# The flow convolution from high and low parts in three products, and the softmax's subtraction on GpSimd

## The diff under test

The flow convolution's weights K1 are split on GpSimd, once, into a float32r value and its remainder K1L. ScalarE's copy WT is written as float32r, and VectorE makes its remainder WL = TP - WT, one slot ahead of the convolution, which is now three float32r products summed in CP: K1 x WT, K1L x WT and K1 x WL. The next turn into TP also waits for WL. The softmax's subtraction of the maximum leaves VectorE and goes to GpSimd, at the end of its slot behind a piece and the row copies; VectorE keeps the maximum. The launch also sets a DMA scratch size.

```diff
-        K1 = sb("K1", [P, 2, P])
+        K1 = sb("K1", [P, 2, P], f32r)
+        K1L = sb("K1L", [P, 2, P], f32r)
-        WT = sb("WT", [P, 2, BANK])
+        WT = sb("WT", [P, 2, BANK], f32r)
+        WL = sb("WL", [P, 2, BANK], f32r)
...
+            c.step(nc.gpsimd.tensor_copy(K1[:], K1F))
+            c.step(nc.gpsimd.tensor_tensor(K1L[:], K1F, K1[:].bitcast(f32), ALU.subtract))
...
+                if s in S.soft:
+                    r, b = S.soft[s]
+                    n = S.soft_no[r, b]
+                    e, mx = E[:, n % 2], MX[:, n % 2]
+                    src = by_pixel(LE[:]) if r == 0 else by_pixel(cur(b))
+                    over = shifted(mx, [[CR, 2], [1, CR], [0, FL]])
+                    if n > 2:
+                        pool.wait_ge(rows_done[S.soft_order[n - 3][0]], S.soft_order[n - 3][1] + 1)
+                    pool.wait_ge(max_made, n)
+                    nc.gpsimd.tensor_tensor(by_pixel(e), src, over, ALU.subtract).then_inc(exp_in, 1)
...
+                if s + 1 in S.conv:
+                    n = S.conv_no[S.conv[s + 1]]
+                    dve.wait_ge(wt_made, n)
+                    if n > 2:
+                        dve.wait_ge(conv_made, n - 2)
+                    nc.vector.tensor_tensor(WL[:, n % 2], TP[:], WT[:, n % 2].bitcast(f32), ALU.subtract).then_inc(wl_made, 1)
+
                 b = S.block_at(s, LOGITS_AT)
...
-                    c.step(nc.vector.tensor_reduce(mx.rearrange("p (c h) -> p c h", c=2), src, AXX, ALU.max))
-                    over = shifted(mx, [[CR, 2], [1, CR], [0, FL]])
-                    nc.vector.tensor_tensor(by_pixel(e), src, over, ALU.subtract).then_inc(exp_in, 1)
+                    nc.vector.tensor_reduce(mx.rearrange("p (c h) -> p c h", c=2), src, AXX, ALU.max).then_inc(max_made, 1)
...
-                nc.tensor.matmul(CP[:], K1[:, 1 if tile[0] == "lc" else 0, :], WT[:, n % 2], start=True,
-                                 stop=True).then_inc(conv_made, 1)
+                nc.tensor.matmul(CP[:], K1[:, part], WT[:, n % 2], start=True, stop=False)
+                nc.tensor.matmul(CP[:], K1L[:, part], WT[:, n % 2], start=False, stop=False)
+                pe.wait_ge(wl_made, n)
+                nc.tensor.matmul(CP[:], K1[:, part], WL[:, n % 2], start=False, stop=True).then_inc(conv_made, 1)
...
                     pe.wait_ge(wt_made, n - 1)
+                    pe.wait_ge(wl_made, n - 1)
```

More of the change, by code:

```diff
@@ L269, in program @@
         MT = CBf[0:QPX * PARTS, 2048:2048 + 4 * P].rearrange("p (k m) -> p k m", k=4)
+        K1F = CBf[:, 2560:2560 + 2 * P].rearrange("p (v m) -> p v m", v=2)
         LCf = LC[:].rearrange("p g n -> p (g n)")
@@ L299, in program @@
         wt_made = sem("wt_made")
+        wl_made = sem("wl_made")
         conv_made = sem("conv_made")
@@ L678, in _ @@
             for dst, src in [(VEC[:], vec), (ID[:], ident), (MK, mask), (CW, carver), (WF, wfgr), (WFX, wfx),
-                             (W2P[:], w2p), (K1[:], fuc1), (K2[:], fuc2)]:
+                             (W2P[:], w2p), (K1F, fuc1), (K2[:], fuc2)]:
                 act.dma_start(dst, src).then_inc(weights_loaded, 16)
@@ L959, in _ @@
                     n = S.soft_no[r, b]
-                    e, mx = E[:, n % 2], MX[:, n % 2]
+                    mx = MX[:, n % 2]
                     if r == 0:
@@ L1050, in conv @@
                 n = S.conv_no[tile]
+                part = 1 if tile[0] == "lc" else 0
                 pe.wait_ge(wt_made, n)
@@ L1203 @@
     arrays = {n: np.ascontiguousarray(v) for n, v in {"x": a["x"], **layout(a)}.items()}
-    nc = bacc.Bacc("TRN2", target_bir_lowering=False, num_devices=1)
+    nc = bacc.Bacc("TRN2", target_bir_lowering=False, num_devices=1, dynamic_dma_scratch_size=8192)
     build(nc, {n: v.shape for n, v in arrays.items()}, a["x"].shape[0])
```

## What the kernel has to compute

```python
h = lrelu(bn_eval(conv(terrain, tfp_w1, tfp_b1), bn1_g, bn1_b))
flow_pref_logits = conv(h, tfp_w2, tfp_b2)
cur = flow_pref_logits
for _ in range(3):
    w = softmax(cur, axis=1)
    u = concatenate([w, flow_pref_logits], axis=1)
    d = lrelu(bn_eval(conv(u, fuc_w1, fuc_b1, pad=1), bn2_g, bn2_b))
    cur = cur + conv(d, fuc_w2, fuc_b2)
final_fw = softmax(cur, axis=1)
convergence = sigmoid(calculate_inflow(final_fw))
entropy = -sum(final_fw * log(final_fw + 1e-08), axis=1) / log(8.0)
gully, ridge = split(conv(x, carver_w, carver_b, pad=1), 2, axis=1)
combined = concatenate([x, convergence * gully, entropy * ridge], axis=1)
return x + conv(combined, fusion_w, fusion_b)
```

## Baseline

| engine or group | busy us | share of span or mean |
|---|---|---|
| PE (matmul) | 2992.8 | 94% |
| VectorE (DVE) | 2266.4 | 71% |
| ScalarE (ACT) | 2327.0 | 73% |
| GpSimd (POOL) | 2217.4 | 69% |
| PE flow convolution, L1054, 1024 instructions | 555.3 | 624 ns each |
| DVE maximum of CUR, L969, x192 | 80.7 | 420 ns each |
| DVE subtraction from CUR, L971, x192 | 146.0 | 760 ns each |
| DVE subtraction from LE, L971, x64 | 35.4 | 553 ns each |

### One profiled run, no edit

One profiled execution on the slowest core, in us unless ns is written; L12 is line 12 of the kernel. 1 busy time (PEld: TensorE's weight loads), 2 busy tenths in 40 slices (PEclk: granted clock), 3 DMA queues, 4 the chain that ended last, 5 costly groups with the idle time before them and its releaser, 6 DMA issues.

```text
span 3193.7 us, 46844 instructions
## 1 busy us (share of the span) xinstructions
PE 2992.8 (94%) x13658; PEld 2061.4 (65%) x13658; DVE 2266.4 (71%) x3933; ACT 2327.0 (73%) x3951; POOL 2217.4 (69%) x3264
## 2 busy tenths in 40 slices
PE   1677999999999999999999999999999999999998
PEld 1334666666666666666666666666666666666676
DVE  5134777777777777777777777777777777777776
ACT  1356777778778777777777787777778777877664
POOL 3646777777777778677777777777776566656664
PEclk9799999999999999999999999999999999999999
DMA  5313555555555555555555555555554544554565
GB/s 152 104 52 90 132 135 131 124 131 137 136 120 135 137 130 127 134 131 137 132 130 124 132 137 140 123 133 131 131 116 101 121 102 110 116 117 106 115 140 108
DMA packets 282444, 394.35 MB, mean 123 GB/s; under 512 B 32416, under 2 KB 257296, under 8 KB 257520
## 3 DMA queue, kind: packets, MB, share of 16 engines
q1 hardware_dynamic: 280800, 388.82, 52.3%
q10 hardware_dynamic: 1392, 2.55, 0.3%
HBM read 278.84 MB, written 69.21 MB: 109 GB/s over the span
## 4 chain that ended last, share of the span: by engine, by line
PE 67%; ACT 11%; POOL 9%; issue 5%; DVE 3%; DMA 2%; SPq 2%; ACTq 0%; POOLq 0%; DVEq 0%
PE PP L1118 25%; PE CP L1054 10%; PE PP L1120 8%; PE TP L1100 5%; PE HP L1068 4%; PE PX L1112 3%; PE PP L1122 3%; PE PP L1121 3%; POOL XL L651 2%; ACT XS L767 2%; ACT XL L763 2%; PE HP L1064 1%; ACT SZ L774 1%; PE OP L1084 1%; ACT XH L764 1%
## 5 line engine op out<-in xcount | busy, mean ns | idle before, releaser
L1118 PE MATMUL PP<-XL,WA 128*128 128x512 f32 x4608 | 1167.1, 398 | 0.0
L1118 PEld LDWEIGHTS PP<-XL,WA 128*128 128x128 f32 x4608 | 874.7, 190 | 197.4 <-issue 1.0
L651 POOL TENSOR_TENSOR XL<-XO,XH 64x774 fp32r<-64x774 f32 x384 | 710.7, 1851 | 30.8
L623 POOL TENSOR_TENSOR E<-E,MX 128x256 f32<-128x256 f32 x256 | 162.3, 634 | 713.6 <-DVE MX L909 712.9
L1054 PE MATMUL CP<-WT,K 128*128 128x512 f32 x1024 | 555.3, 624 | 29.0 <-ACT LC L796 22.7
L896 DVE SCALAR_TENSOR_TENSOR T<-PP,cbias,CB 128x512 f32<-128x512 f32 x512 | 380.7, 744 | 273.7 <-PE PP L1122 273.0
L955 DVE TENSOR_TENSOR XO<-PX,SZ 64x512 f32<-64x512 f32 x512 | 350.2, 684 | 264.2 <-ACT SZ L774 258.3
L774 ACT ACTIVATE SZ<-PX 64x512 f32<-64x512 f32 x512 | 304.7, 595 | 296.6 <-DVE PX L899 289.6
L1120 PE MATMUL PP<-XH,WB 128*128 128x512 f32 x1536 | 444.5, 397 | 0.0
L899 DVE SCALAR_TENSOR_TENSOR PX<-PX,VEC,T 128x512 f32<-128x512 f32 x512 | 388.6, 759 | 18.1
L780 ACT ACTIVATE WT<-TP 128x512 f32<-128x512 f32 x512 | 306.3, 598 | 69.8 <-PE TP L1100 58.2
(11 more groups left out here) (150 smaller groups left out, 4476.0 us busy)
## 6 DMA issues: line engine op xcount, KB each, us to landing
CB<-ce_maps SPq DMA_DIRECT2D x256, 512.0 KB, 6.6
XO<-in_x SPq DMA_DIRECT2D x120, 576.0 KB, 5.8
out<-XO SPq DMA_DIRECT2D x128, 512.0 KB, 4.4
XC<-in_x SPq DMA_DIRECT2D x112, 512.0 KB, 3.9
HW<-E SPq DMA_DIRECT2D x512, 56.0 KB, 1.9
HW<-E SPq DMA_DIRECT2D x512, 7.5 KB, 2.0
HL<-LE SPq DMA_DIRECT2D x128, 56.0 KB, 1.9
LC<-in_x SPq DMA_DIRECT2D x5, 1024.0 KB, 15.5
```

The source lines that it names most:

```text
L651: nc.gpsimd.tensor_tensor(XL[0:C, lines], XF[:, lines], XH[0:C, lines].bitcast(f32), ALU.subtract).then_inc(lo_made, 1)
L1118: nc.tensor.matmul(acc[:], WA[:, tap], XL[:, o + dr:o + dr + 2, dc:dc + W], start=(tap == 0), stop=False)
```

## Timing with the edit

New time over old: 1.097, so slower.

The changed kernel takes 3514.28 us (median of 4 runs, 3512.95 to 3516.53) against 3203.47 us (median of 4 runs, 3200.24 to 3205.58): 311 us more, a ratio of 1.097 (95% interval 1.0957 to 1.0983). The forecast was slower, at 3236 us with an upper bound of 3295 us. The direction held; the size was missed almost tenfold.

What follows compares the result with a forecast made beforehand. TensorE was taken to bound the kernel; 0.7 us lost in one slot less about 0.2 us gained elsewhere gave plus 0.5 us per block, plus 32 us over 64 blocks: 3236 us, range 3140 to 3295 us.

Steps and rivals of the forecast that it cites:

- The step that held: One softmax slot: WL waits for WT ending at 1511.82, so the exponential ends at 1515.40 instead of 1513.46.
- this wait: VectorE's WL, about 0.68 us, waits for ScalarE's late WT ahead of the CUR updates, XO and the maximum.
- The margin: Net per block: 0.7 us lost in one slot against about 0.2 us surviving in the others, plus 0.5 us.
- the other seven slots: Rest of each block: 7 x 0.15 = 1.05 us gain offered, only about 0.2 us expected to survive.
- The step that failed: Per block: one slot loses 0.7 us, the other seven keep about 0.2 us of gain, net plus 0.5 us.
- The priced slot: Slot where ScalarE first reads a group and converts a piece: last product ends 1519.91 instead of 1519.20, losing 0.7 us.
- the whole loss that was forecast: Main phase: plus 0.5 us per block over 64 blocks, plus 32 us in all.
- The gain that was offered: TensorE's flow convolutions: three products 0.71 us instead of 0.86, at most 512 x 0.15 = 77 us, about 3128 us.
- GpSimd's 0.63 us on the way to the exponential: Softmax: GpSimd's subtraction between the maximum and the exponential, priced like the multiplication of the same size, 0.63 us.

## Looking back

### Why the prediction had the direction right and the size wrong

**The main cause.** The three-product convolution needs a low part, WL = TP - WT, which VectorE makes. The change put it in the middle of VectorE's in-order program, where it waits for ScalarE's WT, ahead of the CUR and LE updates, XO and the softmax's maximum. VectorE stood idle before WL for 791 us in all, 790.3 us of it waiting for WT. With WL moved behind that work, and the same instructions on every engine, the kernel took 3218.29 us instead of 3514.28, against 3202.74 before: 296 of the 311 us were that place in the order. The idle time before WL fell to 24 us. With the subtraction put back on VectorE as well, the same move took 275 us off (3560.43 to 3285.62 us).

**How the wait becomes time.** Before, VectorE's CUR ran while ScalarE was still on its piece, and XO while ScalarE copied WT. Behind WL they run after WT, one after the other, and ScalarE's exponential follows them. ScalarE takes its next piece only behind that exponential, and the next WT only behind that piece. So VectorE and ScalarE alternate instead of overlapping. The chain that ended last shows it: TensorE's share fell from 67% to 11%, and VectorE and ScalarE have 28% and 26%. TensorE's granted clock is no cause in the main phase: from 800 to 2500 us it was 0.99 of full speed after and 1.00 before. In the first 340 us, where TensorE was busy for 183 us after and 200 us before, it was 0.85 and 0.92; what that is worth there, no run separates.

**The step that held.** The prediction picked this wait and followed it through one slot, from ScalarE's WT to the late exponential and on to the next convolution. It put the exponential's end 8.00 us after the start of that slot's convolution (1515.40 - 1507.40); it came at 1517.30 - 1509.11 = 8.19 us. Before, it was 1513.46 - 1507.40 = 6.06 us. So the direction rests on a mechanism that the runs bear out. The margin was a guess, though: with all of the 1.05 us per block that it offered the other seven slots, the same sum would have come out faster.

**The step that failed.** The prediction let one slot of eight lose 0.7 us and the other seven gain about 0.2 us together: plus 0.5 us per block. Measured, a regular block takes 51.02 us instead of 45.46, plus 5.56 us. The priced slot lost 1.44 us from one PX to the next, twice as much. By the prediction's own measure, from the convolution of one slot to the end of the next one, it put 0.7 us; TensorE's turn behind that next convolution starts at 1522.00 - 1509.11 = 12.89 us instead of 1519.03 - 1507.40 = 11.63, so 1.26 us later. Two other slots lost more than the priced one, and the prediction had them only as a smaller gain. The step after the softmax of slot 6 lost 1.67 us: the same late exponential, and TensorE waits 1.77 us for ScalarE's HD. The step from slot 1 to 2 lost 1.66 us: VectorE's entropy and inflow work for the maps is late by the same wait and is slowed under GpSimd's piece (one instruction takes 1.26 us instead of 0.18), the main tile's T and PX follow it, ScalarE waits 2.94 us for PX, and TensorE 1.29 us for WT. WL waits for WT in every slot, and VectorE stood idle before it in six of the eight slots of this block, for 12.52 us; the wait should have been followed through a whole block, with VectorE's own long slots, before a term was set for the rest. The sum also had no term for the filling of the pipeline: the first main tile starts 29 us later (342.25 us instead of 313.53), almost as much as the whole loss that was forecast.

**The gain that was offered.** The prediction offered at most 77 us, 0.15 us for each of 512 convolutions, on the reading that TensorE bounds the main phase. The price of the products was right: three cost 0.70 us on the chain. With the products alone, and no WL, the kernel took 3173.50 us against 3200.44, 27 us less. The rest went off the critical path: the chain then runs for 17.5 us of a 45 us block through VectorE and GpSimd's pieces, and GpSimd's share of it rose from 9% to 24%. That the chain ran through TensorE without a gap in most slots was true of the kernel before, but other engines stood close behind it.

**The softmax's subtraction.** Moved to GpSimd with nothing else changed, it costs 0.2% (3211.34 us). Beside WL it helps: with it put back on VectorE, the changed kernel took 3560.43 us instead of 3514.28; with WL placed later, 1.0265 instead of 1.0045 times the time before. The prediction counted GpSimd's 0.63 us on the way to the exponential but not what it takes off VectorE: 201 us of busy time in the run with WL later and the subtraction on VectorE. That move alone, with the one float32 product of before, delays the first main tile from 313.53 to 331.91 us. What remains open is the last 0.45% with WL placed later. Its regular block is 45.26 us, no longer than before. By the two profiles its first main tile starts 13 us later, the first 47 blocks take 7 us less together, and those behind them 17 us more; why, no run took apart.

### What to carry to other kernels

In an in-order engine, place an instruction that waits on another engine behind the work that does not need it; the wait delays all that stands behind it, and here its place alone was worth 296 of 3514 us. When such a wait is added, follow it through one full period of the schedule, across all engines, before calling the damage local. Before pricing a gain on the busiest engine, look for what stands just behind it.

### What the runs showed of the hardware that was not expected

VectorE's subtraction of a 128x512 float32 tile took 691 ns on average with TP in PSUM and WT in SBUF as inputs, and 1088 ns with two constant weight tiles in SBUF in their place; in that run GpSimd's cast to XH rose from 825 to 1025 ns. Its timeline shows the two engines holding each other up:

```profile
1502.34 1.85 POOL L658 TENSOR_TENSOR XL<-XO,XH 64x774 fp32r<-64x774 f32 x1
1502.60 2.15 DVE L942 TENSOR_TENSOR WL<-WA 128x512 fp32r<-128x512 f32 x1
```

The subtraction that starts behind GpSimd's piece XL takes 2.15 us and ends 0.56 us after it. At 1508.73 us a subtraction starts first and takes 0.77 us, and GpSimd's cast, which starts 0.17 us behind it, takes 1.29 us. The shortest subtraction took 627 ns in either form, the longest 2252 ns with both inputs in SBUF and 694 ns with one in PSUM, so the form by itself is not the slower one.

The Trainium skill's page "SBUF — State Buffer", in its section "Who interferes with whom", says that a VectorE instruction with two SBUF inputs contends with a GpSimd instruction that reads SBUF, because its second input comes through a read interface that both share. The trace agrees, by the durations above.
